# Seventy-two of 400 one-hot sort columns written as one-word indirect DMAs into a DRAM table

**Profiler page.** One profiled execution on the slowest core, in us unless ns is written; L12 is line 12 of the kernel. 1 busy time (PEld: TensorE's weight loads), 2 busy tenths in 40 slices (PEclk: granted clock), 3 DMA queues, 4 the chain that ended last, 5 costly groups with the idle time before them and its releaser, 6 DMA issues.

```text
span 1457.4 us, 24715 instructions
## 1 busy us (share of the span) xinstructions
PE 1178.5 (81%) x6818; PEld 829.2 (57%) x6819; DVE 877.4 (60%) x2097; ACT 536.4 (37%) x1433; POOL 871.9 (60%) x979
## 2 busy tenths in 40 slices
PE   6799969998737767877877787787896599999966
PEld 4575534433324445544544454454686599999954
DVE  7599979999925555555555555455445544433415
ACT  3567656767402222222322322222343032333224
POOL 5262239999876666666677666665001267765537
PEclk9899989999967998888898899789997599999988
DMA  5000000000032232232232222325386122222266
GB/s 157 16 28 15 15 12 1 0 0 0 15 101 84 87 91 84 87 91 88 87 90 87 87 88 86 90 88 79 117 264 229 30 72 69 71 72 70 69 178 193
DMA packets 50241, 116.01 MB, mean 80 GB/s; under 512 B 11113, under 2 KB 24783, under 8 KB 50040
## 3 DMA queue, kind: packets, MB, share of 16 engines
q0 software_dynamic: 26832, 74.54, 17.7%
q1 hardware_dynamic: 23336, 40.64, 9.2%
HBM read 97.15 MB, written 17.99 MB: 79 GB/s over the span
## 4 chain that ended last, share of the span: by engine, by line
PE 52%; issue 15%; DVE 10%; another core or an unknown queue 7%; POOL 4%; DMA 4%; DVEq 3%; ACT 2%; SPq 1%; POOLq 0%; ACTq 0%
PE bank L1847 13%; PE bank L2098 8%; PE bank L2109 8%; POOL big L678 3%; DVE node_buf L1312 2%; PE bank L1907 2%; PE bank L1791 2%; PE bank L1899 2%; DVE big L1239 2%; PE bank L2011 2%; PE bank L1808 2%; DMA big<-moe_rows 2%; PE bank L1919 1%; PE bank L1717 1%
## 5 line engine op out<-in xcount | busy, mean ns | idle before, releaser
L738 POOL DMA_INDIRECT big<-msg_rows,const x416 | 426.5, 1025 | 193.2 <-issue 95.3
L1312 DVE TENSOR_TENSOR node_buf<-node_buf,bank 125x256 f32 x416 | 174.6, 420 | 290.6 <-PE bank L1847 121.9
L1847 PE MATMUL bank<-big 128*128 128x256 f32 x832 | 266.8, 451 | 63.5 <-DVE node_buf L1312 53.4
L1847 PEld LDWEIGHTS bank<-big 128*128 128x128 f32 x832 | 167.8, 221 | 122.6 <-DVE node_buf L1312 69.7
L994 ACT ACTIVATE big<-bank 128x500 f32<-128x500 f32 (+1 forms) x208 | 110.1, 571 | 240.2 <-remote 122.8
L1239 DVE TENSOR_SCALAR big<-bank,big 125x416 bf16<-125x416 f16 x400 | 180.8, 480 | 0.0
L722 POOL TENSOR_TENSOR big<-big 125x512 f32<-125x512 f32 x125 | 142.2, 1173 | 10.6 <-PE bank L1791 9.3
L1088 ACT ACTIVATE mid<-bank,const 128x128 f32<-128x128 f32 x256 | 73.0, 368 | 194.8 <-PE bank L2098 181.8
L678 POOL TENSOR_TENSOR big<-big 125x256 f32<-125x256 f32 (+1 forms) x100 | 55.4, 554 | 112.6 <-ACT big L815 106.7
L2109 PE MATMUL bank<-big,mid 128*128 x512 | 121.0, 380 | 0.0
L1717 PE MATMUL bank<-big 125*128 125x416 bf16 x400 | 101.9, 345 | 22.0 <-DVE big L1239 11.3
(11 more groups left out here) (317 smaller groups left out, 2103.8 us busy)
## 6 DMA issues: line engine op xcount, KB each, us to landing
big<-L_ffn_w SPq DMA_DIRECT2D x32, 512.0 KB, 6.0
big<-msg_rows,const POOLq DMA_INDIRECT x416
big<-moe_rows SPq DMA_DIRECT2D x10, 560.0 KB
msg_rows<-big SPq DMA_DIRECT2D x25, 125.0 KB
xn_rows<-mid POOLq DMA_DIRECT2D x5, 625.0 KB, 5.9
x_buf<-x SPq DMA_DIRECT2D x5, 560.0 KB
big<-xn_rows SPq DMA_DIRECT2D x5, 560.0 KB
out<-big SPq DMA_DIRECT2D x5, 560.0 KB
```

The costliest lines, as they stand in the source:

```text
L738: pool.indirect_dma_start(msgs[slot], None, msg_rows, bass.IndirectOffsetOnAxis(edge_idx[:, n:n + 1], 0)).then_inc(msgs_in[slot // 2], 16)
L1312: dve.tensor_tensor(rows, rows, agg_ps[2 * half + j][0:P, :], ALU.add).then_inc(s.agg_add, 1)
L1847: mm(agg_ps[k % 4], hot_src[:, turn, k, :], msgs[slot], start=True, stop=True, skip_group_check=True).then_inc(s.agg_mm, 1)
```

**Timings so far.**

| | us |
|---|---|
| median of 3 runs | 1455.02 (1454.37 to 1455.14) |
| the profiled execution's own time | 1459.07 |
| its span in the profile | 1457.4 |
| busy in the span: PE / DVE / ACT / POOL | 1178.5 / 877.4 / 536.4 / 871.9 |
| mean granted TensorE clock | 0.899 |

**Computes.**

```python
xn = _layernorm(x, axis=-1)
x = x + gnn(xn, edges) + mix(xn)      # gnn: msgs = mlp(x[dst]); agg = segment_sum(msgs, src); mlp(x + agg)
x = x + ffn(_layernorm(x, axis=-1))   # 16 experts, two of them per node
```

**Modification.** 72 columns (328 to 399) no longer go through hot tiles and PE. Each is written by POOL as one indirect DMA: 125 words of 4 bytes, each to its own row of the DRAM tensor `sort_rows` (53,248 rows of one word). 64 of them are issued in the front, after `sort_key_ok`, and one behind POOL's work in each of key tiles 0 to 7. SP fills the DRAM tensor with zeros at the start (213 KB, between the edges' loads and the second group of x), and when all 72 have landed it loads it into the SBUF tile `table`; `sorted_list` adds `sort_ps` and `table` first.

Around it: `PER` and `RING` go from 10 to 7, so a key tile has 7 columns; ACT makes 4 of 7 `hot_d` (before 5 of 10); POOL makes four heads' products and DVE four; POOL's `halve` is done for tiles 0 to 12 only, and those of 13 to 24 become one `reduce_sum` each on DVE, ten of them in the middle of DVE's 16 columns of front tiles 15 to 24 and two after the last; POOL clears the source of the zeros.

```diff
-PER = 10
-RING = 10
+PER = 7
+RING = 7
+SCATTERED = 72
+COLUMNS = EC - SCATTERED
+POOL_NORMS = 13
+KEY_SCATTERS = 8
+POOL_HEADS = 4
-KEY_ACT = (1, 3, 5, 7, 9)
+KEY_ACT = (1, 3, 5, 6)
...
             sp.dma_start(dst_i, dst.rearrange("(p e) -> p e", e=EC)).then_inc(s.edges_in, 16)
+            sp.wait_ge(s.consts, 1)
+            by_place = sort_rows.rearrange("(p q) o -> p (q o)", q=NQ)
+            sp.dma_start(by_place, zeros).then_inc(s.table_moved, 16)
...
+            sp.wait_ge(s.scattered, 16 * SCATTERED)
+            sp.dma_start(table, by_place).then_inc(s.table_moved, 16)
...
+            for t in range(POOL_NORMS):
+                halve(t)
+            pool.wait_ge(s.table_moved, 16)
+            pool.wait_ge(s.sort_key_ok, 1)
+
+            def scatter(n):
+                pool.indirect_dma_start(sort_rows, bass.IndirectOffsetOnAxis(scatter_at[:, n:n + 1], 0),
+                                        scatter_val[:, n:n + 1], None).then_inc(s.scattered, 16)
+
+            for n in range(SCATTERED - KEY_SCATTERS):
+                scatter(n)
...
-                for h in range(5):
-                    if h % 4 == 0 and not at(t, (0,)):
-                        pool.wait_ge(s.head_mm, t * 2 + h // 4 - 1)
+                for h in range(POOL_HEADS):
+                    if h == 0 and not at(t, (0,)):
+                        pool.wait_ge(s.head_mm, t * 2 - 1)
...
-            key_tiles(pool, k_features)
+            for t in range(T):
+                k_features(t, t % 2)
+                if t < KEY_SCATTERS:
+                    scatter(SCATTERED - KEY_SCATTERS + t)
...
+            act.wait_ge(s.table_moved, 16)
             for g in range(1, T // G):
...
+            tail = slice(COLUMNS, EC)
+            dve.scalar_tensor_tensor(scatter_at, slot_r[:, tail], float(NQ), slot_q[:, tail], ALU.mult, ALU.add)
+            dve.tensor_tensor(scatter_val, val_dst[:, tail], pow_loc[:, tail], ALU.mult)
...
-            columns(0, 0, EARLY - 16, 16, FRONT_ACT)
-            norms(0, T - G, 1)
-            columns(EARLY - 16, EARLY - 16, 16, 16, FRONT_ACT)
+            def square_sums(t):
+                dve.wait_ge(s.sq_ok, t + 1)
+                dve.reduce_sum(norm[:, t, :], sq.rearrange("p (h d) -> p h d", h=2 * H), axis=AX.X).then_inc(s.norm_part, 1)
+
+            for t in range(T - EARLY // 16, T):
+                first = 16 * (t - T) + EARLY
+                if t == T - 1:
+                    norms(0, T - G, 1)
+                columns(first, first, 8, 16, FRONT_ACT)
+                square_sums(t - 2)
+                columns(first + 8, first + 8, 8, 16, FRONT_ACT)
+            square_sums(T - 2)
+            square_sums(T - 1)
...
             def sorted_list():
-                dve.wait_ge(s.col_mm, EC)
-                step(dve.tensor_scalar(slot_bits, sort_ps.bitcast(I32), 13, None, ALU.logical_shift_right))
+                dve.wait_ge(s.col_mm, COLUMNS)
+                dve.wait_ge(s.table_moved, 32)
+                step(dve.tensor_tensor(table, sort_ps, table, ALU.add))
+                step(dve.tensor_scalar(slot_bits, table.bitcast(I32), 13, None, ALU.logical_shift_right))
...
-                for j, (lo, hi) in enumerate(((0, 4), (4, 7), (7, 10))):
+                for j, (lo, hi) in enumerate(((0, 2), (2, 4), (4, 6), (6, 7))):
...
-                    lo, hi = ((0, 3), (3, 5), (5, 8), (8, 10))[n]
+                    lo, hi = ((0, 2), (2, 4), (4, 6), (6, 7))[n]
```

More of the change, by code:

```diff
@@ L43 @@
 LN_EPS = 1e-5
+assert EARLY + (T - 1) * PER == COLUMNS and PER % RING == 0
 assert NQ * SLOT >= E + NB * (SLOT - 1) - SLOT + 1 and NT * SLOT > 2 * N + NX * (SLOT - 1) - SLOT
@@ L146, in __init__ @@
         self.sorted_ok = sem("sorted_ok")
+        self.scattered = sem("scattered")
+        self.table_moved = sem("table_moved")
         self.hot_src_ok = sem("hot_src_ok")
@@ L381, in program @@
         dst_i = b.take([EC], I32, parts=P)
+        table_at = b.at
         loc_f = b.take([EC], parts=P)
@@ L411, in program @@
         slot_pair = big[:, sorting + NQ * 5:sorting + NQ * 6]
-        b.at = sort_end = max(after, b.at)
+        b.at = sort_end = max(after, b.at, sorting + 8 * NQ)
+        table = big[:, table_at:table_at + NQ]
+        zeros = node_buf[:, 23 * D:23 * D + NQ]
+        scatter_val = pos[:, 0:SCATTERED]
+        scatter_at = pos[:, SCATTERED:2 * SCATTERED].bitcast(I32)
         norm = b.take([T, 2 * H], parts=P)
@@ L475, in program @@
         key_bank = [bank[0], bank[4]]
-        kd_ps = [bank[5 + i][0:P, 0:144].rearrange("p (h d) -> p h d", h=3) for i in range(2)]
+        kd_ps = [bank[5 + i][0:P, 0:48 * (H - POOL_HEADS)].rearrange("p (h d) -> p h d", h=H - POOL_HEADS) for i in range(2)]
         v_sum_ps = [bank[2][:, 385:386], bank[3][:, 385:386]]
@@ L628, in _ @@
             zero(head_mask)
+            pool.memset(zeros, 0.0)
             pool.memset(ones, 1.0)
@@ L918, in k_rows @@
                 if not at(t, (0, 1)):
-                    act.wait_ge(s.pairs_too_ok, t * 3 - 3)
-                act.activation(kd_ps[turn], kd[:, turn, 5:8, :], ACT.Copy).then_inc(s.kd_ps_ok, 1)
+                    act.wait_ge(s.pairs_too_ok, (t - 1) * (H - POOL_HEADS))
+                act.activation(kd_ps[turn], kd[:, turn, POOL_HEADS:H, :], ACT.Copy).then_inc(s.kd_ps_ok, 1)
                 if not at(t, (0, 1)):
@@ L1228, in _, with columns @@
             step(dve.scalar_tensor_tensor(slot_r, slot_q, -float(SLOT), pos, ALU.mult, ALU.add))
+            apart(dve)
+            tail = slice(COLUMNS, EC)
+            dve.scalar_tensor_tensor(scatter_at, slot_r[:, tail], float(NQ), slot_q[:, tail], ALU.mult, ALU.add)
+            dve.tensor_tensor(scatter_val, val_dst[:, tail], pow_loc[:, tail], ALU.mult)
             dve.tensor_scalar(neg_slot_r, slot_r, -1.0, None, ALU.mult).then_inc(s.sort_key_ok, 1)
-            def columns(first, place, count, per, on_act):
+            def columns(first, place, count, per, on_act, ring=0):
                 for c in range(count):
-                    hot_q, hot_d = col_hot[(place + c) % RING]
+                    hot_q, hot_d = col_hot[(ring + place + c) % RING]
                     col = lambda a: a[:, bass.ds(first + c, 1)]
@@ L1283, in k_tile @@
                     sorted_list()
-                for j, (lo, hi) in enumerate(((0, 4), (4, 7), (7, 10))):
+                for j, (lo, hi) in enumerate(((0, 2), (2, 4), (4, 6), (6, 7))):
                     if not at(t, (T - 1,)):
-                        columns(t * PER + EARLY + lo, lo, hi - lo, PER, KEY_ACT)
+                        columns(t * PER + EARLY + lo, lo, hi - lo, PER, KEY_ACT, EARLY)
                     pair_product(t, turn, j)
@@ L1715, in columns @@
                         pe.wait_ge(s.col_val_ok, values[c])
-                    group = dict(start=at(first, (0,)) and c == 0, stop=at(first, (EC - count,)) and c == count - 1)
+                    group = dict(start=at(first, (0,)) and c == 0, stop=at(first, (COLUMNS - count,)) and c == count - 1)
                     mm(sort_ps, hot_d, hot_q, skip_group_check=True, **group).then_inc(s.col_mm, 1)
@@ L1800, in some_columns @@
                 def some_columns(n):
-                    lo, hi = ((0, 3), (3, 5), (5, 8), (8, 10))[n]
+                    lo, hi = ((0, 2), (2, 4), (4, 6), (6, 7))[n]
                     if not last_one:
-                        columns(t * PER + EARLY + lo, lo, hi - lo, {c - lo: 50 + t * 5 + k + 1 for k, c in enumerate(KEY_ACT)})
+                        columns(t * PER + EARLY + lo, EARLY + lo, hi - lo,
+                                {c - lo: 50 + t * len(KEY_ACT) + k + 1 for k, c in enumerate(KEY_ACT)})
                 pe.wait_ge(s.k_row_ok, t + 1)
```

19 lines of the change are left out of this document (11 added, 8 removed).

**Forecast.** DVE was taken to bound the front and the key stage. +5.2 us up to the first key column, -17.7 in the key stage and 0 behind gave -12.5, from 1455.02 to 1442.5; range 1436.5 to 1453.5, about 0.8.

**Outcome.** Run time went down by 0.66%.

The changed kernel took 1446.82 us in the median of 5 runs (1442.43 to 1452.17), the kernel before 1455.14 (1454.37 to 1462.25). The ratio is 0.9934, with a 95% interval of 0.9907 to 0.9961: 9.6 us faster, between 5.7 and 13.5. (The two medians are 8.3 apart; the ratio counts.) Forecast were 12.5 us and 1442.5. The profiled execution took 1452.17 with a span of 1450.5.

What follows compares the result with a forecast made beforehand.

Steps and rivals of the forecast that it cites:

- The bound and the direction: DVE sets front and key stage; gains up to `sorted_ok` move everything behind by as much; faster given 0.78.
- The front's start: Before the front columns: zeros' store delays x by 1.1 us, two new DVE operations add 0.3; sort keys 1.4 later.
- The reductions: Front tiles on DVE: 0.60 us each, nine ahead of tile 24's column 7, +5.4 (bounds 3.6 and 10.8).
- No stall by the ring: Front, ring of 7: PE's qkv block lasts about 3 us, 5 columns of 0.58, so DVE does not stall.
- The tail: From last front column to key stage: squares, sums, bucket ends, norms 1.32; first key column at 220.5, 5.2 later.
- POOL's start: Start of the key stage on POOL: 216.1, after the last message store has landed at about 216.
- The scatters: POOL's one-word scatters cost 1.25 us each (bounds 1.2 and 2.27); 64 end at 190.5, hidden in the idle front.
- sign (a): In the new profile: 64 indirect DMAs of POOL from about 110.5, 1.25 apart, ended before 200.
- rival 1: Scatters cost too much: above 1.65 us each the front pays, at 1.78 the sign turns, at 2.27 1490; chance 0.17.
- The key tile's loop: Key tiles without scatter: DVE's products and PE's heads 4 to 7 form a loop of 6.2 us a tile.
- sorted_list: End of key stage: adding the table costs +0.5, POOL's nearer end gives back 0.5; together 0.
- the 1.0 added for such a wait: First key tiles: 1.0 us added for DVE waiting for PE with less cover, moving `sorted_list` from 372.9 to 373.9.

Runs made afterwards that it cites:

- e_heads5: The changed kernel with POOL multiplying five heads' pairs and DVE three, instead of four each: 1460.47 us, ratio 1.0039 to the kernel before.
- e_zeros_late: The changed kernel with the zeros' store behind the loads of x and the small constants: 1455.18 us, ratio 0.9957 to the kernel before.
- e_no_scatter: The changed kernel without its 72 scatters and the wait for them, so the list lacks their edges: 1441.44 us, ratio 0.9914 to the kernel before.
- e_small_sums: The changed kernel with each DVE reduction summing 2 of its 32 elements (norms wrong): 1444.35 us, ratio 0.9923 to the kernel before.
- f69_ring14: The changed kernel with 69 scatters in the front, 3 in key tiles, plus 14 column buffers instead of 7: 1446.70 us, ratio 0.9935.
- f69_split3: The changed kernel with 69 scatters in the front, plus DVE's columns 3, 2, 1, 1 ahead of its products instead of 2, 2, 2, 1: 1439.88 us, 0.9891.
- e_front72: The changed kernel with all 72 scatters in the front, none in key tiles: 1446.86 us, ratio 0.9951 to the kernel before.
- best_c: The changed kernel with 69 front scatters, columns 3, 2, 1, 1, bucket ends between the last two reductions, POOL's preparations before the store wait: 1444.36 us, 0.9879.
- f69_tail: The changed kernel with 69 scatters in the front, plus DVE's bucket ends between the last two reductions: 1442.10 us, ratio 0.9925.
- best_a: The changed kernel with 69 scatters in the front, columns 3, 2, 1, 1 and bucket ends between the last two reductions: 1446.90 us, ratio 0.9918.
- best_b: The changed kernel with 68 front scatters, columns 3, 2, 1, 1, bucket ends between the last two reductions, POOL's preparations before the store wait: 1443.19 us, 0.9883.

**Why the prediction was right, and where its sum was off.**

**The bound and the direction.** DVE set both stretches and the gain was passed on from `sorted_list`. That the columns need the head's move beside them is shown by e_heads5. The forecast of -12.5 lies inside the interval of -5.7 to -13.5, near its larger end; in the profile `sorted_list` starts at 376.82 instead of 386.38, 9.6 earlier, where 373.9 was forecast.

**The front's start.** +1.4 was forecast and +0.9 seen (110.06), but e_zeros_late does not bear out the +1.1 for the zeros: it took 1.1 us of transfer for 1.1 us of delay, and the chain varies by more than that by itself. The two small operations took 0.43 (0.65 in e_no_scatter) where 0.3 was forecast. That +0.9 is near +1.4 proves neither term.

**The reductions.** A step of 0.60 was taken from the product and is what the timeline shows (114.86 to 115.46); the durations were 676 to 689 ns. e_small_sums bears out the nine of them: with 2 of 32 elements about 4 of the 5.4 us are gone.

**No stall by the ring: wrong as a fact, right in the sum.** DVE waited 2.64 us for PE in the front of the profiled execution. f69_ring14 shows that this costs nothing, since DVE would else wait as long for the square behind PE's block. From the first column to the last reduction the forecast says about 105.2 (110.6 to 215.8), and seven of the twelve fronts with full reductions took 104.87 to 105.47. The 107.1 of the profiled execution goes with PE's last block: in 208 to 213.5 its granted clock was 0.59 of full speed, a mixture of its two levels, 1.2 and 2.4 GHz, after 0.96 between 190 and 207 and with PE busy throughout. In the same stretch of e_no_scatter and f69_split3, with A at 104.9, it was 0.75. No run tests the clock by itself. The windows of the changed kernel (length, busy times, clock):

```profile
208.00:213.50 5.50, 5.50 (x14) 2.91 (x13) 3.74 (x12) 0.41 (x2) 1.44 (x2) 0.59 0.04 1
190.00:207.00 17.00, 12.67 (x58) 6.88 (x56) 16.93 (x45) 10.84 (x30) 13.41 (x12) 0.96 0.13 17
```

**The tail.** The first key column came 5.3 behind the last reduction instead of 4.7: the bucket ends took as long as thought, but the norms (L1275 to L1278) 2.54 instead of 1.32, mostly because L1278 took 1.19 beside POOL's products. Without them it took 0.18 (e_front72), and 0.24 beside scatters, on four times the width (the earlier norms, 202.13). By the Trainium skill, "SBUF — State Buffer", Who interferes with whom, a tensor_scalar may use DVE's two-port mode and is then held until a GpSimd instruction that came first has ended, while tensor_reduce never contends on trn2. The traces agree with the first: 1.19 is one product of POOL (1.17). Of the second they show little: no reduction ran beside a product, and the one that ran beside POOL's cast (best_c, 217.21) took 0.69, as the others. f69_tail shows that an earlier first key column is worth little, 0.3 to 1.1 of the 3.2 us. The sum of the prediction did not hang on it: it went from POOL's start at 216.1 to `sorted_list`, and the +5.2 cancels in it. What was missed there is POOL's start, which came 0.95 behind the last reduction where 0.3 was forecast.

**The scatters.** This is the term that was mis-sized. A step in the front was 1.49 (1.19 and 0.30 between), where 1.25 was taken: the row of the 128-row scatter was nearer than that of the gather, and the 0.30 had to be added to it. The 1.125 of the earlier trace rows is a mean; in the changed kernel's profile the median is 1.172:

```profile
L798 POOL DMA_INDIRECT moe_rows<-mid,const x64: 958/1172/1191, 1156.3 to 1389.2; - x64
```

The 64 therefore ended at 209.7 and not before 200, as sign (a) had it. It lay under the 1.65 of rival 1, so this cost nothing; the idle time of POOL's front took up the error. In the key tiles 1.25 was nearly right, 7.05 a tile against 6.95. The steps did not grow over 64 in a row. One step was longer, that from the 39th scatter to the 40th, and it was 3.60 to 3.62 in all twelve kernels with scatters; its cause is open:

```profile
172.77 1.20 POOL L709 DMA_INDIRECT sort_rows<-big  x1 [2.43 <-issue]
```

The Trainium skill, "DMA: Bandwidth & Descriptors", Specifications, has transfers under 512 B done by read-modify-write; no run shows what this costs in the queues, and POOL's step stayed at 1.49.

**The key tile's loop.** 6.2 a tile, from the heads 4 to 7 that two columns don't cover: 6.19 measured, and f69_split3 removed it. From tile 3 to the last scatter DVE kept POOL's pace of 7.04 a tile, as forecast. Key stage 154.4 against 153.4.

**sorted_list.** 0 was forecast and -0.2 found: 7.35 us from its start to the first gather (376.82 to 384.17), before 7.57.

**What is left of the difference.** From the last reduction to `sorted_list` the forecast has 158.1 and three profiles 159.7, so 1.6 us were missed: 0.65 by POOL's start, 0.7 by eight tiles of 7.04 instead of 6.95, the rest in the first tiles (the second tile with a scatter took 8.38; the 1.0 added for such a wait was nearly enough). The remaining 2.6 of the medians (8.3 against 12.5) lie within what A and C vary by on unedited code. Whether C is longer after the change is open: thirteen profiles with it have 1060.0 to 1069.8, 1065.6 in the mean, the one profile before 1063.4. If it is, that takes back up to about 2 us of the gain.

**What to carry to other kernels.**

When a stage is bound by two engines that hand one buffer to each other, cost the loop (last use, the other engine's work, the way back), and look whether the order of the independent work can cover it. Here moving one column ahead of the first product was worth 5.4 us, half as much as the whole change. Work that moves to an idle engine is free up to that engine's next appointment and is paid for behind it (here about 0.6 us for each scatter): find the appointment (here the landing of a store), not the idle share. And judge an edit by the stretch of the trace that it can touch, since stretches with the same instructions may vary by more than it is worth; and look at the start of every engine that the stretch hangs on, or the edit is credited with an accident of that start.

**What the runs showed of the hardware.**

- A one-word scatter of 125 rows costs POOL 1.18 to 1.19 us and 0.30 to the next, a scatter of 128 rows of 1 KB 1.17 in the median: 1 KB a row instead of 4 bytes makes it no dearer for POOL. A gather of 128 rows of 1 KB is cheaper, 0.95. The count of rows was not varied.
- DVE's recorded durations can grow while its steps stay. In f69_split3 the product goes from 0.69 near 250 us to 0.92 near 360, always with 0.59 to 0.60 to the next start, and best_a and best_b are alike. Having no wait left is not enough for it: DVE is as full in the kernel before and in best_c (the windows below, in this order, with columns as in the earlier trace rows), and there the product stays at 0.67. What brings it about is open. Read steps, not durations.

```profile
227.00:386.00 159.00, 144.12 (x859) 64.08 (x858) 159.00 (x406) 110.96 (x314) 150.42 (x161) 1.00 0.00 0
252.00:364.00 112.00, 103.62 (x662) 48.44 (x663) 112.00 (x265) 80.19 (x229) 104.26 (x115) 1.00 0.00 0
```

- A 213 KB store ahead of a chain of loads delayed nothing that could be seen: the chain ended at 33.63 to 35.50 with it ahead, at 34.66 with it behind and at 34.09 without it.
